# Graph attention layer, 128 graphs, one core: context products at the head of a slot, and one low part ahead of the statistics

**Profiler page.** One profiled execution on the slowest core, in us unless ns is written; L12 is line 12 of the kernel. 1 busy time (PEld: TensorE's weight loads), 2 busy tenths in 40 slices (PEclk: granted clock), 3 DMA queues, 4 the chain that ended last, 5 costly groups with the idle time before them and its releaser, 6 DMA issues.

```text
span 1115.7 us, 26079 instructions
## 1 busy us (share of the span) xinstructions
PE 1082.1 (97%) x8082; PEld 1078.4 (97%) x8082; DVE 999.1 (90%) x3285; ACT 980.6 (88%) x2887; POOL 847.4 (76%) x1029
## 2 busy tenths in 40 slices
PE   3899999999999999999999999999999999999996
PEld 3899999999999999999999999999999999999996
DVE  6799999999999999999999999999999999999885
ACT  4689899899899899899899899899899899899884
POOL 2477877877877877877877877877877877877864
PEclk9999999999999999999999999999999999999999
DMA  9265555565555556555565555565555565555441
GB/s 208 73 176 170 172 168 162 159 175 171 173 162 168 159 167 178 173 164 166 160 177 169 172 162 170 158 177 169 172 164 159 167 177 169 172 158 159 145 135 51
DMA packets 216827, 180.99 MB, mean 162 GB/s; under 512 B 101616, under 2 KB 200560, under 8 KB 216688
## 3 DMA queue, kind: packets, MB, share of 16 engines
q1 hardware_dynamic: 215344, 179.12, 55.1%
q10 hardware_dynamic: 1344, 0.20, 0.2%
HBM read 104.53 MB, written 74.71 MB: 161 GB/s over the span
## 4 chain that ended last, share of the span: by engine, by line
POOL 67%; issue 28%; PE 2%; ACT 1%; SPq 1%; DVE 1%; DMA 0%; POOLq 0%; DVEq 0%
POOL pt_lo L314 20%; POOL xt_lo L298 12%; POOL x_bf L309 11%; POOL probs L335 9%; POOL rstd L325 6%; POOL edge_bias L292 3%; POOL shift L328 3%; POOL var_eps L322 3%; DMA stage_k<-in_L_gnn_Wk_dram 0%; SPq L210 0%; PE b_ps L696 0%; PE ac_ps L696 0%; PE ac_ps L697 0%; ACT q_hi L425 0%; PE ac_ps L698 0%
## 5 line engine op out<-in xcount | busy, mean ns | idle before, releaser
L335 POOL TENSOR_TENSOR probs<-probs,prob_inv 128x768 f32<-128x768 f32 x128 | 188.4, 1472 | 174.7 <-DVE prob_inv L605 174.7
L396 ACT ACTIVATE probs<-neg_scores,neg_max 128x128 f32<-128x128 f32 x768 | 301.5, 395 | 13.5 <-DVE neg_max L549 8.9
L314 POOL TENSOR_TENSOR pt_lo<-pt,pt_hi 128x768 fp32r<-128x768 f32 x126 | 232.3, 1843 | 2.9 <-ACT pt_hi L389 2.9
L549 DVE CUSTOM_DVE_ANT_0 neg_scores<-sc_ps,edge_bias 128x128 f32<-128x128 f32 x768 | 178.8, 281 | 4.9 <-PE sc_ps L698 0.7
L298 POOL TENSOR_TENSOR xt_lo<-xt,xt_hi 128x384 fp32r<-128x384 f32 x128 | 132.5, 1035 | 31.0 <-ACT xt_hi L383 21.2
L582 DVE SCALAR_TENSOR_TENSOR k_lo<-ac_ps,bk_col,k_hi 64x256 fp32r<-64x256 f32 x256 | 123.6, 483 | 33.1 <-ACT k_hi L414 31.0
L593 DVE TENSOR_TENSOR ctx_lo<-pc_ps,ctx_hi 64x384 fp32r<-64x384 f32 x250 | 138.7, 555 | 12.7 <-ACT ctx_hi L425 2.8
L414 ACT ACTIVATE k_hi<-ac_ps,bk_col 64x256 fp32r<-64x256 f32 x256 | 120.1, 469 | 33.8 <-PE ac_ps L698 28.3
L396 ACT ACTIVATION_READ_ACCUMULATOR probs<-neg_scores,neg_max 128x1 f32 x768 | 145.0, 189 | 0.0
L425 ACT CAST ctx_hi<-pc_ps 64x384 fp32r<-64x384 f32 x250 | 118.6, 474 | 26.8 <-PE pc_ps L698 21.1
L696 PE MATMUL b_ps<-wv_hi,xt_hi 128*128 128x384 f32 x384 | 130.9, 341 | 1.6 <-DVE k_lo L582 1.6
(11 more groups left out here) (102 smaller groups left out, 3929.5 us busy)
## 6 DMA issues: line engine op xcount, KB each, us to landing
moved<-turned SPq DMA_DIRECT2D x126, 384.0 KB, 2.3
pt<-moved SPq DMA_DIRECT2D x504, 96.0 KB, 2.2
x_quad<-in_x_dram SPq DMA_DIRECT2D x128, 192.0 KB, 3.9
x_in<-in_x_dram SPq DMA_DIRECT2D x128, 192.0 KB, 2.6
out_dram<-normed SPq DMA_DIRECT2D x128, 192.0 KB, 2.3
adj_in<-in_adj_dram SPq DMA_DIRECT2D x128, 16.0 KB, 2.3
stage_q<-in_L_gnn_Wq_dram SPq DMA_DIRECT2D x4, 144.0 KB, 3.3
stage_k<-in_L_gnn_Wk_dram SPq DMA_DIRECT2D x4, 144.0 KB, 5.1
```

The lines of the kernel that those rows point to most:

```text
L314: nc.gpsimd.tensor_tensor(pt_lo[:, r, :].rearrange("k (h a j) -> k h a j", h=HEADS, a=QUADS), pt[:, at, :].rearrange("k (a h j) -> k h a j ...
L335: nc.gpsimd.tensor_tensor(p, p, r, ALU.mult).then_inc(probs_done, 1)
L396: last = nc.scalar.activation(probs[:, s.half(0), cols], neg_scores[:, cols], ACT.Exp, scale=-1.0, bias=neg_max[:, s.half(0), h:h + 1], ac ...
L549: last = nc.vector.tensor_tensor_reduce(out=neg_scores[:, cols], in0=sc_ps[:, cols], in1=edge_bias[:, s.half(0), :], scale=-1.0, scalar=FL ...
```

**Timings so far.**

| what | before |
|---|---|
| median of three runs | 1117.66 us (1116.41 to 1118.21) |
| the profiled execution, its own time | 1117.51 us |
| its span in the profile | 1115.7 us |
| granted TensorE clock, mean | 0.996 |
| TensorE busy | 1082.1 us, 97% |
| VectorE busy | 999.1 us, 90% |
| ScalarE busy | 980.6 us, 88% |
| GpSimd busy | 847.4 us, 76% |

**Reference program.**

```python
# x (128, 128, 384) float32, adj (128, 128, 128) bool; all W are 384 x 384
q, k, v = heads(x @ Wq + bq), heads(x @ Wk + bk), heads(x @ Wv + bv)
scores = einsum('bhqd,bhkd->bhqk', q, k) / sqrt(64)
probs = softmax(scores + where(adj, 0.0, NEG)[:, None], axis=-1)
ctx = einsum('bhqk,bhkd->bhqd', probs, v)      # back to (128, 128, 384)
y = x + (ctx @ Wf + bf)
out = (y - mean(y)) / sqrt(var(y) + 1e-05)
```

**Patch.** On TensorE, the context of the graph four slots back moves from behind product 0 to the head of the slot, ahead of the scores. On VectorE, the low part of product 1 moves from behind the statistics of the layer norm to ahead of them. ScalarE and GpSimd keep their order.

```diff
@@ VectorE, slot(s)
                 if s.has(-1):
                     probs_turned(s)
+                if s.qk():
+                    qk_low(s, 1)
                 if s.before().has(-4):
                     statistics(s.before())
-                if s.qk():
-                    qk_low(s, 1)
                 if s.before().has(-4):
                     mean_and_var(s.before())
                 if s.qk():
@@ TensorE, slot(s)
             def slot(s):
+                if s.before().has(-3):
+                    context(s.before())
                 if s.has(0):
                     scores(s)
                 if s.qk():
                     qk_products(s, 1)
                     qk_products(s, 0)
-                if s.before().has(-3):
-                    context(s.before())
                 if s.qk():
                     qk_products(s, 2)
                 if s.has(1):
```

**Outcome.** The kernel now needs 10.0% more time.

| what | before | after |
|---|---|---|
| median | 1117.68 us | 1229.78 us (1228.81 to 1230.75, four runs) |
| ratio, 95% interval | 1 | 1.1002 (1.0987 to 1.1016) |
| the profiled execution's span | 1115.7 us | 1227.0 us |
| TensorE busy | 1082.1 us, 97% | 1120.4 us, 91% |
| slot whose product 1 is for k ("k slot") | 8.37 us | 9.44 us |

The kernel became 112.1 us slower.

What follows compares the result with a forecast made beforehand. TensorE was taken to bound the kernel, made to wait by the chain the context used to cover; waits of 0.80 and 0.95 us, mean 0.88 us over about 122 full slots, gave +107 us: 1225 us, 8 in 10 between 1207 and 1240.

Steps and rivals of the forecast that it cites:

- bound the kernel without a gap: Steady part: context, product 2 and values fill their TensorE windows at full granted clock; a slot takes 8.37 us.
- a wait of 0.80 us: Slots with product 1 for q: projection waits for product 0's chain, 3.34 + 0.05 us, less 2.59 us of work.
- only the second: Matmuls on TensorE: the same order might run some ns faster or slower each, 10 us at most.
- 0.95 us: Slots with product 1 for k: the projection begins some 0.95 us late in all.
- the wait ahead of the values: Slots with product 1 for k: low part out about 2.2 us after it, against 2.1 us of cover; wait 0.1 us.
- the rest of the sum: VectorE behind product 1's low part: statistics 0.52, mean 0.2, product 0's low part 0.5, context's low part 1.12 us.
- The swap on VectorE saves only the statistics' 0.5 us ahead of values, and gives them back ahead of the projection: VectorE, product 1's low part ahead of the statistics: 0.5 us gained for values, the same lost for the projection.
- The other way that was named: ScalarE and VectorE still deliver within the spare 0.28 us, TensorE is never late; 1117 us, same 0.02.

**Why the prediction was right, and where one step of it missed.**

A slot is the work for one graph; k slots, where product 1 is for k, and q slots, where it is for q, take turns. The cause of the 112.1 us: the change takes the context, 1.03 us of work on TensorE, out from between products 1 and 0 and the projection, and puts it at the head of the slot. ScalarE and VectorE make the high and low parts in a fixed order, those of the context behind those of products 1 and 0, so the context's low part comes as late as these products allow, and the projection, which now stands 1.03 us nearer to them, waits for it: 0.78 us in a q slot and some 0.67 in a k slot, where the values ahead of it wait too. In a q slot the chain starts at product 0, in a k slot at product 1, with the statistics in it by the swap on VectorE.

By size, the move alone cost 76 us (1194.22 against 1118.15 us) and the swap on top of it 36. With the move as it is, the statistics back in place, and only the order of the parts on ScalarE and VectorE turned, context first, the kernel took 1131.82 us: 62 of the 76 us were that order. The 14 left go with a second wait, of the values for the low part of product 1 in k slots, which the move also brought nearer; it is read from the trace of that run (k slots of 8.73 us, q slots of 8.26), and no run took it away. And with the scores put back at the head and the context behind them, products 1 and 0 as late as in the changed kernel, it took 1223.63 us: the later scores are 6 us of the loss, not its cause.

Point by point:

- TensorE was said to bound the kernel without a gap, 8.37 us a slot. So it was, for both kinds of slot.
- Where product 1 is for q, a wait of 0.80 us was predicted, from a chain of 3.34 us with 2.59 us of work to cover it. The wait was 0.78 us in nearly every such slot, and the slot grew by 0.78. Two things outside the sum cancelled, by luck: the first matmul after a wait cost 0.11 us more, and the matmuls ahead of it ran 0.11 us faster over the slot. The prediction had named only the second as possible, with either sign.
- Where product 1 is for k, 0.95 us was predicted; it was 1.07 (9.44 against 8.37 us). The projection began 0.97 us later in the slot, as said. Its parts were sized less well: the wait ahead of the values was given as 0.1 us and was 0.22, and the delay behind that, 0.85 by the rest of the sum, was 0.78: a wait of some 0.67 us, and 0.11 for the values' own first matmul after their wait. The slot grew by 0.10 more as the projection's first matmul, behind its wait, was slower.
- "The swap on VectorE saves only the statistics' 0.5 us ahead of values, and gives them back ahead of the projection": this step failed. It saved almost nothing. With the move alone, product 2 took 1.20 us from its first matmul to that of the values, and 1.24 us with the swap on top. The low part waits for its high part, and the statistics had fitted into that idle time of about 0.5 us. But it gave up 0.60 us: behind the low part the statistics, 0.56 us and the step to the next instruction, delay all that stands between it and the projection. In total the swap cost 35.6 us on top of the move (1229.78 against 1194.22) and 12.75 us by itself (1130.90 against 1118.15), where the slack of 0.28 us ahead of the projection took up part of it. The prediction had the 0.52 us in its sum for the projection, so its time did not suffer from this; a forecast of the move without the swap would have.
- The sum was 0.88 us over 122 slots, +107 us; measured, (1.07 + 0.78) / 2 = 0.93 us over the same number is +113 us, beside the 112.1 us of the runs.
- The other way that was named, that ScalarE and VectorE deliver within the 0.28 us that was spare, did not come about: both waited for their input in the q slot after (0.48 and 0.27 us), and the chain was as long as before, 3.32 us.

The repeating gap on TensorE could be taken for a lack of buffers: the Trainium skill, Perfetto Trace Analysis, Optimization Strategy (under Identifying Performance Opportunities), says that the same bubble over a stretch "can mean there isn't enough SBUF/PSUM for the next tile to be allocated". Here it was order: the run with the context's parts first has the same buffers, and its q slots have no gap. The Trainium skill, Perfetto Trace Analysis, Identifying the Most-Contended Engine, warns that the busy share of the matmul row is no good measure of how close TensorE is to its roofline; this trace agrees, as the row went from 1082.1 to 1120.4 us busy with the same 8082 matmuls.

**What to carry to other kernels.**

When a product is moved on TensorE, follow what it leaves behind: work that stood between a product and its consumer was the cover for the chain of steps between them that take results out of PSUM. Turn the order on the other engines along with TensorE's, or the last link comes late: here that alone was worth 62 us. An instruction that fills an idle stretch of its engine gains nothing by being moved, and where it lands it delays what stands behind it by its whole length, here 0.60 us, as far as no slack takes that up. Look for both kinds of slack in the rows: the idle time that ends each link, and the gap between the last link and its consumer, here 0.28 us against a shift of 1.03 us.

**What the runs showed of the hardware.**

- The first matmul after a wait takes longer to hand over: in a q slot of the changed kernel the projection's first began at 576.25 and its second at 576.54, 0.29 us later, where the ones that follow begin 0.17 us apart, for 384 columns. So each such wait cost about 0.11 us on top of its length; the q slots' projections took 1.68 us after a wait and 1.57 without, in the kernel before.
- Nine matmuls of 256 columns took 1.02 us in some places and 1.06 in others, at the full granted clock. Before, the scores and products 1 and 0 took 1.06, the context and product 2 took 1.02, in every slot; in the q slots of the changed kernel the scores and all three products took 1.02. The Trainium skill, TensorE: Matmul & The Clock Gate, Back-to-back issue gap, gives columns / 2.4 GHz + 2.5 ns for the gap of a matmul by itself, and says that this under-counts with few columns in a stream of weight loads and matmuls; for nine of 256 columns it makes 0.98 us, as an estimate. The trace is above it in both cases. What makes the difference between 1.02 and 1.06 wasn't tried and stays open. By it the kernel with the swap alone has q slots of 8.30 us, and the one with the context's parts first q slots of 8.26 us, under the 8.37 of before.
